# Layer 0 of a two-layer attention and expert kernel: ScalarE issues the transfers of the row maxima in its own queue

**Trace summary.** How to read it: one execution, slowest core, us unless ns; L and a number is a source line. 1 busy time by engine, 2 the same in 40 slices (tenths; PEclk the granted TensorE clock), 3 DMA queues, 4 the chain that set the end, 5 groups by cost and what they waited for, 6 DMA issues and landing times. The chain is left out here.

```text
span 804.4 us, 17110 instructions
## 1 busy us (share of the span) xinstructions
PE 630.1 (78%) x4397; PEld 356.2 (44%) x4398; DVE 507.7 (63%) x1469; ACT 379.3 (47%) x837; POOL 423.7 (53%) x523
## 2 busy tenths in 40 slices
PE   2247895996978996978969997689886189999950
PEld 0123343543534543434435453466654146666630
DVE  6647774874766784758757771598887334454425
ACT  1203472572654753744735766456565034444420
POOL 6662472572563751834734734277877425555540
PEclk9999898997989997989988999799999679999985
DMA  2222113112022021122121102412121122222208
GB/s 53 90 81 69 40 42 97 40 63 86 29 75 81 22 95 68 34 87 70 42 94 41 52 18 67 187 42 70 49 66 57 37 53 72 76 73 73 78 26 313
DMA packets 43428, 56.43 MB, mean 70 GB/s; under 512 B 6577, under 2 KB 34101, under 8 KB 41536
## 3 DMA queue, kind: packets, MB, share of 16 engines
q1 hardware_dynamic: 37856, 45.01, 17.5%
q0 software_dynamic: 4352, 8.47, 3.1%
q10 hardware_dynamic: 1152, 2.10, 0.7%
HBM read 32.34 MB, written 23.21 MB: 69 GB/s over the span
## 5 line engine op out<-in xcount | busy, mean ns | idle before, releaser
L625 DVE TENSOR_REDUCE mneg<-A 128x1 f32<-128x256 f32 x496 | 224.2, 486 | 124.4 <-PE A L784 118.5
L511 ACT ACTIVATE Pb<-SB 128x512 f32<-128x512 f32 (+1 forms) x256 | 177.4, 701 | 187.3 <-PE SB L806 186.7
L806 PE MATMUL SB<-Qs,Ks 128*128 128x384 bf16 (+1 forms) x512 | 117.2, 314 | 43.5 <-DMA Qs<-mT 36.2
L777 PE MATMUL A<-Ks,Qs 128*128 128x256 bf16 x496 | 137.2, 315 | 16.5 <-DMA Ks<-parts_dram 8.2
L389 POOL TENSOR_SCALAR_AFFINE_SELECT Pb<-Pb 128x512 f32<-128x512 f32 x96 | 60.9, 635 | 132.7 <-ACT Pb L511 131.8
L784 PE MATMUL A<-mask,ident 128*128 128x128 bf16 x496 | 126.5, 255 | 1.9 <-issue 1.9
L1576 POOL DMA_INDIRECT results<-y,xt x72 | 70.7, 982 | 71.8 <-issue 37.7
L816 PE MATMUL PV<-Pb,Va 128*32 128x256 f32 (+1 forms) x1024 | 99.7, 462 | 1.6 <-POOL Pb L394 1.5
L806 PEld LDWEIGHTS SB<-Qs,Ks 128*128 128x128 bf16 x512 | 37.6, 100 | 130.5 <-issue 96.2
L394 POOL TENSOR_SCALAR_AFFINE_SELECT Pb<-Pb 128x512 f32<-128x512 f32 x96 | 61.3, 639 | 51.1 <-ACT Pb L511 50.3
L1680 PE MATMUL UP<-w_up,xT 128*128 x144 | 80.7, 643 | 1.5 <-ACT xT L1589 1.0
(11 more groups left out here) (205 smaller groups left out, 1054.1 us busy)
## 6 DMA issues: line engine op xcount, KB each, us to landing
xt<-expert_rows SPq DMA_DIRECT2D x72, 65.0 KB, 1.8
yb<-results SPq DMA_DIRECT2D x8, 512.0 KB, 6.9
parts_dram<-qp SPq DMA_DIRECT2D x9, 384.0 KB, 2.5
parts_dram<-kp SPq DMA_DIRECT2D x9, 384.0 KB, 2.5
Qs<-parts_dram SPq DMA_DIRECT2D x16, 192.0 KB
Ks<-parts_dram SPq DMA_DIRECT2D x16, 192.0 KB
xb<-in_x SPq DMA_DIRECT2D x9, 256.0 KB, 2.8
base_dram<-base SPq DMA_DIRECT2D x9, 256.0 KB, 2.1
```

The lines of the kernel that those rows point to most:

```text
L511: act.activation(Pb[:, kt, 2 * half:2 * half + 2, 0:w], SB[u % 2][:, :, 0:w], ACT.Exp).then_inc(act_exp, 1)
L625: nc.vector.tensor_reduce(mneg[:, par, qb * HG + h:qb * HG + h + 1], bank_of(step, n, banks)[:, 0:window(qb)[1]], AX.X, ALU.max, negate=Tr ...
L777: nc.tensor.matmul(out[:, 0:w], Qs[pg][:, h // 2, qb * P:(qb + 1) * P], Ks[pg][:, k_slot(h), lo:lo + w], start=True, stop=True)
L806: mm = nc.tensor.matmul(SB[u % 2][:, j, 0:w], Ks[p][:, k_slot(h), kt * P:(kt + 1) * P], Qs[p][:, h // 2, lo:lo + w], start=True, stop=True)
```

**Old kernel.**

| what | value |
|---|---|
| time, median of 3 runs | 804.8 us (804.24 to 806.43) |
| the profiled execution: its own time | 806.14 us |
| the profiled execution: span of the profile | 804.4 us |
| mean granted clock of TensorE | 0.921 |
| busy in the span: PE | 630.1 us (78%) |
| busy in the span: DVE | 507.7 us (63%) |
| busy in the span: POOL | 423.7 us (53%) |
| busy in the span: ACT | 379.3 us (47%) |
| first 500 us (about layer 0): PE busy, ACT busy | 398.82 us, 249.20 us |
| idle time of PE ahead of the score matmuls (L806), all | 43.5 us |
| of it ended by a transfer of the maxima (Qs<-mT) | 36.2 us |
| transfers of the maxima, 4 KB each | 64, 614 to 699 ns of SP for each issue |

**Reference program.**

```python
# x: (8, 512, 128); 16 heads of size 8; window 128 on both sides
xn = layernorm(x)
qkv = xn @ w_in.T + b_in
q, k, v = split(qkv, 3)                        # -> (8, 16, 512, 8) each
scores = (q @ k.T) / sqrt(8)
scores = where(abs(i - j) <= 128, scores, -1e30)
ctx = softmax(scores, axis=-1) @ v
x1 = x + xn + ctx @ w_out.T + b_out + int8_ffn(xn)
# layer 1: single-head attention and a top-2 mixture of 8 experts on layernorm(x1)
```

**Change tried.**

`place_max`, with its waits, moves from SP's program to ACT's, right behind each `evac_mT`. SP keeps all other transfers in the same order.

```diff
     @block.sync
-        def place_max(step, hg, pg):
-            wait(act_mT, step + 1)
-            if not (isinstance(step, int) and step == 0):
-                wait(dma_m, 32 * step)
-            for par in range(2):
-                r0 = 64 * par + MROW
-                sp.dma_start(Qs[pg][r0:r0 + 2, 2 * hg:2 * hg + 2, :],
-                             mT[4 * par:4 * par + 4, hg % 2, :]).then_inc(dma_m, 16)
...
                 load_q(b + 1, o)
-            place_max(STEPS * b + 1, 1, p)
             if not last:
                 load_k(b + 1, o)
             if not first:
                 wait(dma_base_w, 16 * b)
                 sp.dma_start(base_r[:], base_dram[b - 1]).then_inc(dma_base_r, 16)
-            place_max(STEPS * b + 2, 2, p)
...
-            place_max(STEPS * b + 3, 3, p)
             if not last:
                 store_parts(b + 2, 0)
-                place_max(STEPS * b + 4, 0, o)
                 store_parts(b + 2, 1)
...
     @block.scalar
+        def place_max(step, hg, pg):
+            wait(act_mT, step + 1)
+            if not (isinstance(step, int) and step == 0):
+                wait(dma_m, 32 * step)
+            for par in range(2):
+                r0 = 64 * par + MROW
+                act.dma_start(Qs[pg][r0:r0 + 2, 2 * hg:2 * hg + 2, :],
+                              mT[4 * par:4 * par + 4, hg % 2, :]).then_inc(dma_m, 16)
...
         evac_mT(0, 0)
+        place_max(0, 0, 0)
...
                 if (u % UNITS == 2 if u >= UNITS or not first else u == 3) and not (last and u // UNITS == STEPS - 1):
-                    evac_mT(STEPS * b + u // UNITS + 1, (u // UNITS + 1) % STEPS)
+                    hg = (u // UNITS + 1) % STEPS
+                    evac_mT(STEPS * b + u // UNITS + 1, hg)
+                    place_max(STEPS * b + u // UNITS + 1, hg, p if hg else 1 - p)
```

More of the change, by code:

```diff
@@ L151, in layer0 @@
     misc16 = misc[:, 0:256].bitcast(BF16)
-    sp_passed, pool_passed, dve_passed = sem("sp_passed"), sem("pool_passed"), sem("dve_passed")
+    sp_passed, pool_passed, dve_passed, act_passed = (
+        sem(n) for n in ("sp_passed", "pool_passed", "dve_passed", "act_passed"))
     names = """dma_w dma_x dma_base_r dma_base_w dma_pq dma_pk dma_stack dma_m dma_later pool_later
@@ L251, in _ @@
         store_parts(1, 1)
-        place_max(0, 0, 0)
         wait(pool_b2, 2)
@@ L463, in _, with wait @@
     def _(act):
+        def wait(sem, value):
+            act.wait_ge(sem, value)
+            if not isinstance(value, int):
+                act.sem_inc(act_passed)
         act.wait_ge(dma_w, 16 * NCONST)
```

**Effect.** New time over old: 1.0123, so slower.

With the change the kernel takes 814.56 us (median of 7 runs, 813.44 to 816.04) against 804.72 us for the kernel before (8 runs beside it): the ratio is 1.0123, with an interval of 1.0109 to 1.0137. It is slower by some 10 us. The profiled execution took 816.88 us, with a span of 815.1 us and a mean granted clock of 0.927.

A forecast was written before the change was run, and what follows sets the result against it. The prediction took PE to set the pace where the change acts. A gain of 8 to 16 us less 7 to 14 us for ACT's issues summed to near zero: 804.0 us, range 794 to 812.

The forecast's parts named there:

- the removed wait: Score matmuls of step 1, layer 0: four long batches keep 4 to 12 us, three short ones about 4: 8 to 16.
- ACT's issues: Between two exponentials, 32 times: 1.34 us a pair plus the copy wait, costing PE 7 to 14 us in all.
- the wait for the maxima goes: First score matmul of step 1: ACT issues near 181.1, maxima land before PE needs them near 189, so PE stops waiting.
- the low clock: PE after long waits: granted clock 0.50 for some 5 us, estimated at 2.3 us a time; the new stall brings it again.
- the next gate: out_x1 waits for base_r until 205.5 to 207.4; of some 9.8 us a long batch keeps 3.3 to 5.2, minus 2.3.
- steps 0 and 1 as hidden: ACT's issues in steps 0 and 1 hidden by gaps; steps 2 and 3 cost PE 0.5 to 1 us each.
- The rival named in the prediction: base_r no earlier, exponentials a full microsecond late per issue in late steps: 811 us; chance 0.38 for any slower result.

**Why the prediction was wrong.**

The main cause of the 10 us (814.6 us against 804.7): ACT stands still while it issues, about 1.3 us for a pair of transfers, and the exponentials behind it come too late for PE. With the steps whose wait was short given to ACT, and the long wait left as it was, the kernel took 818.6 us against 803.7, 14.9 us more; with the reloads spread over more DMA engines, so that hardly any wait of this kind is left, the change cost 16.0 us (775.1 against 759.1).

The forecast of 804 us was a sum of two terms, 8 to 16 us won by the removed wait less 7 to 14 us lost to ACT's issues. The trace of the changed kernel gives 5.8 us won and 16.6 us lost. Both terms were mis-sized the same way, each by some 6 us from its middle; by an estimate from these figures either miss alone would have given about 809 us, within the range of 794 to 812, and together they gave 814.6.

**That the wait for the maxima goes: right.** The stretch from unit 2 to unit 10 of a batch's 32 units, which holds the wait at unit 8, fell by 44.8 us over seven batches: 36.2 us is all the time that PE had stood for the maxima in layer 0, and the low clock behind the four long waits, at the forecast's 2.3 us a time, would be most of the rest. ACT issued the maxima of batch 2 in its own queue 0.9 us after their copy to mT began, where SP had issued them after 5.7 us, and PE's waits for them fell from 36.2 to 0.2 us.

**That the next gate, the transfer that PE or DVE waits for next, takes most of it: right, but it took more than forecast.** base_r was said to land hardly sooner, out_x1 to stand until 205.5 to 207.4 us and the low clock to come back. In batch 2 out_x1 started 27.4 us after the copy of the maxima, against 30.3 before: some 3 us sooner, where 3.3 to 5.2 were forecast before the clock was taken off. At unit 16 PE waited for the Ks stack, which had not been named, in the same 5 to 6 us. The granted clock was 0.50 afterwards, as it had been after the old wait. Of the 44.8 us, 39.0 came back in the stretch from unit 10 to 18: the four long batches kept 4.8 us of the 4 to 12 forecast, the three short ones 1.0 of about 4, with ACT's issue at unit 10 included. With the reloads spread over more DMA engines this gate was gone and the changed kernel took 775.1 us, some 40 us less, 5 of them at the first load. With only the long-waiting step given to ACT the kernel took 803.2 us, ratio 0.9992, but there the maxima of the next step, still issued by SP, stood behind the same reloads.

**That ACT's issues cost 7 to 14 us: too small.** This is the step that failed most. It had 1.34 us of issue for a pair, plus the wait for ACT's own copy; the trace shows 1.27 to 1.36 us of issue, and 1.65 to 1.73 us between the copy and the next exponential in the hardware loop. In the last batch, written out, that gap is 1.34 us and the first issue starts 0.03 us after the copy ends, so the wait for the copy costs next to nothing; the other 0.3 us shows up in the loop alone, and its cause and its part in the loss were not tested. The forecast took steps 0 and 1 as hidden and put 0.5 to 1 us on each of two late units in a batch. The issue at unit 2 was hidden indeed (a stretch of 13.2 us with the change and 13.3 without, once the gate is gone), the one at 10 was not: 12.2 us instead of 11.8. At 18 a stretch grew by 0.55 us, at 26 by 1.1 us, and where that stretch crosses the turn of the hardware loop by 1.0 and 1.8 us. And the last batch was left out of the sum, which has 14 places, two in each of seven batches: there are no maxima to find any more (DVE is idle), PE and ACT pass units back and forth without slack, and after one pair of issues PE waited 1.78 us; the clock then fell to half, and the stretch grew by 4.0 us. In all, the stretches without the gate (from unit 18 on, and the last batch) grew by 16.6 us, where 7 to 14 had been forecast for all.

The clock in the last batch, from the windows of the kernel after, and from those of the kernel before at the same units:

```profile
496.00:498.00 2.00, 2.00 (x16) 0.66 (x16) 0.00 (x0) 0.90 (x2) 1.23 (x2) 0.50 0.46 84
498.00:500.00 2.00, 2.00 (x12) 0.61 (x12) 0.00 (x0) 0.74 (x2) 0.64 (x1) 0.50 0.27 88
```
```profile
488.00:490.00 2.00, 2.00 (x22) 0.63 (x21) 0.00 (x0) 1.52 (x3) 1.22 (x2) 1.00 0.82 243
490.00:492.00 2.00, 2.00 (x20) 0.68 (x22) 0.00 (x0) 1.41 (x3) 1.26 (x2) 1.00 0.49 124
```

PE shows 2.00 us busy in each, but 16 and 12 matmuls in 2 us instead of 22 and 20: at 0.50, the lower of its two levels (1.2 of 2.4 GHz), the same work takes longer. Eight products of the exponentials with V that took 0.64 us before took 1.08 us here.

The rival named in the prediction, base_r landing no earlier and each issue delaying the exponentials by a full microsecond in the late steps, 811 us, came nearest: base_r landed some 27 us after the copy of the maxima in both kernels. It too lacked the last batch.

**What to carry to other kernels.**

An engine that is idle for half of the time can still have no room: what counts is whether a unit of its work may start later by the length of the insertion, here 1.3 to 1.7 us between two exponentials with two score buffers, and that has to be read at every place where it is inserted, the last round included. Before a wait behind a queue is bypassed, look at what else comes out of that queue: the next user of it can take the time over unless it has as much slack; here 39.0 of 44.8 us went that way. Where the DMA share stands at a small round part of the engines while everything waits, look at the shape of the transfers first; here that was worth 45 us with the maxima left where they were.

**What the runs showed of the hardware that I had not expected.**

The tail of the reloads kept no more than two engines' worth of sixteen busy (share 0.13, 53 GB/s, for 8 us and more in batch 2), and eight rows per transfer instead of 16 or 24 lifted the share to 0.4 to 0.5 at the same bytes; base_r landed after 4.3 us instead of 17.2. An issue of a transfer of maxima from ACT took as long as one from SP (median 624 and 646 ns), and the profile counts nothing of it as ACT's busy time: 379.3 us both before and after. Around each pair ACT lost another 0.3 us in the hardware loop, and 0.1 us in the last batch, which is written out.
